# Causal attention of a transformer layer on one Trainium2 chip: products in groups of four tiles, rope products on half the rows, and a fixed table for the work between them

## The diff under test

Scores and weighted sums go in quads of four steps: four score products, then four rope products, then the four steps of weighted sums of the quad before, then a fixed slot of the next head's work. A rope product takes only the 64 rows of its head. Half of k's rope tiles lie in rows 0 to 63 and half in rows 64 to 127 (halves 0, 1, 1, 0 in a quad), and a DMA copies q's rope into the other 64 rows (`A_QX`). Scores use four PSUM banks, weighted sums one pair instead of two. The order of the projections differs (q's first, k's last), and the norm of k takes 12 products. GpSimd issues the weight loads of the head after next behind the first four steps of a head. The zeroing of k's rope rows falls away, and the squares for k's norm read 512 columns of rope at a time from two buffers. The diff, cut:

```diff
     elif h == NH - 1:
-        order = qn + kn[:2] + nq + kn[2:] + v[:1] + nk + v[1:]
-    elif qr:
-        order = qr[:1] + kn + qr[1:] + nk + qn + v[:1] + nq + v[1:]
+        order = qn + kn[:3] + nq + kn[3:] + v[:1] + nk + v[1:]
     else:
-        order = kn + qn[:1] + nk + qn[1:] + v[:1] + nq + v[1:]
-    size = {"kn": (4, 216), "qn": (12, 216), "qr": (12, 216), "v": (16, 57), "nk": (8, 110),
-            "nq": (8, 110)}
+        order = (qr[:1] + kn[:2] + qn[:1] + qr[1:] + qn[1:] + kn[2:3] + nq + kn[3:] + v[:1] + nk
+                 + v[1:])
+    size = {"kn": (4, 216), "qn": (12, 216), "qr": (12, 216), "v": (16, 57), "nk": (12, 55),
+            "nq": (8, 80)}
     return [(kind, at, t, *size[kind]) for kind, at, t in order]
...
+SLOTS = ((("qr", 12),), (("kn", 4), ("kn", 4)), (("qn", 12),), (("qr", 12),), (("qn", 10),),
+         (("qn", 2), ("qn", 12)), (("qn", 12), ("kn", 4)), (("nq", 8), ("kn", 4), ("v", 16)),
+         (("nk", 12), ("v", 16), ("v", 16)), (("v", 16),))
+SLOTS_LAST = ((("qn", 10),), (("qn", 2), ("qn", 5)), (("qn", 7), ("qn", 3)), (("qn", 9),),
+              (("qn", 6),), (("qn", 6), ("kn", 4)), (("kn", 4), ("kn", 4)), *SLOTS[7:])
+O_NEED = (2480, 1500, 2480, 2150, 1500, 2480, 2150, 2150, 1500, 1000)
...
         def sync_load_kr(e, h):
 
+
             b = h % 2
-            e.dma_start(B(A_KR[b], 2048, 64 * b, 64 * b + 64),
-                        kr_spill[64 * h:64 * h + 64, :]).then_inc(S[f"kr_in{b}"], 16)
+            rows = kr_spill[64 * h:64 * h + 64, :].rearrange("p (g b t) -> p g b t", b=4, t=128)
+            for half in range(2):
+                dst = B(A_KR[b], 1024, 64 * half, 64 * half + 64).rearrange(
+                    "p (g b t) -> p g b t", b=2, t=128)
+                src = rows[:, :, 1:3, :] if half else rows[:, :, 0:4:3, :]
+                e.dma_start(dst, src).then_inc(S[f"kr_in{b}"], 16)
+
+        def sync_swap_q(e, h):
+
+            b = h % 2
+            e.wait_ge(S["pj_ev"], (place(h, "qr") if h == 0 or h % 2 == 0 else
+                                   place(h - 1, "qr")) + 1)
+            if h >= 2:
+                e.wait_ge(S["s_pe"], NS * (h - 1))
+            src, dst = (64, 0) if b else (0, 64)
+            for half in range(2):
+                e.dma_start(B(A_QX[half], 1024, dst, dst + 64),
+                            B(A_QR[(h // 2) % 2] + 1024 * half, 1024, src, src + 64)).then_inc(
+                                S[f"qx_in{b}"], 16)
...
             for h in range(NH):
-                e.wait_ge(S["pj_pe"], G_BASE[h + 1])
-                if h + 2 < NH:
-                    pool_load_head(e, h + 2)
-                if h == NH - 2:
-                    pool_load_ow(e, 14)
-                    pool_load_ow(e, 15)
                 for n, (qg, j, r) in enumerate(STEPS):
                     if j >= 4 * qg:
                         st = NS * h + n
@@ -531,6 +543,13 @@
                         dg = B(A_P + 512 * (st % NP) + 128 * r, 128)
                         e.tensor_tensor(dg, dg, B(O_KEEP, 128), ALU.mult).then_inc(
                             S["mask_rdy"], 1)
+                    if n == 3:
+                        e.wait_ge(S["pj_pe"], G_BASE[h + 1])
+                        if h + 2 < NH:
+                            pool_load_head(e, h + 2)
+                        if h == NH - 2:
+                            pool_load_ow(e, 14)
+                            pool_load_ow(e, 15)
...
             pe_scores(e, 0)
+            for piece in FILL_FIRST:
+                pe_proj(e, *piece)
             for h in range(NH):
-                for n in range(NS):
-                    st = NS * h + n
-                    if st + 1 < NS * NH:
-                        pe_scores(e, st + 1)
-                    for piece in FILL[h][n]:
+                for n in range(NQ):
+                    quad = NQ * h + n
+                    if quad + 1 < NQ * NH:
+                        pe_scores(e, quad + 1)
+                    norm = [p for p in FILL[h][n][:1] if p[1] in ("nk", "nq")]
+                    for piece in norm:
+                        pe_proj(e, *piece)
+                    for st in range(4 * quad, 4 * quad + 4):
+                        pe_pv(e, st)
+                    for piece in FILL[h][n][len(norm):]:
                         pe_proj(e, *piece)
                     if h == NH - 1:
                         for g, k in O_FILL[n]:
                             pe_first_out(e, g, k)
-                    if st >= 1:
-                        pe_pv(e, st - 1)
-            for g, k in O_FILL[NS]:
-                pe_first_out(e, g, k)
-            pe_pv(e, NS * NH - 1)
...
-        def pe_scores(e, st):
-            h, n = divmod(st, NS)
-            qg, j, r = STEPS[n]
-            b = h % 2
-            if n == 0:
-                e.wait_ge(S["pj_ev"], max(place(h, "qn"), place(h, "kn"),
-                                          place(h, "qr") if h == 0 else 0) + 1)
-            if st >= 2:
-                e.wait_ge(S["exp_act"], st - 1)
-            o, w = 128 * r, 512 - 128 * r
-            q0 = 512 * qg + o
-            e.matmul(PB(st % 2, o, w), B(A_KN[b] + 128 * j, 128),
-                     B(A_QN[b] + q0, w), start=True, stop=False, skip_group_check=True)
-            e.matmul(PB(st % 2, o, w), B(A_KR[b] + 128 * j, 128),
-                     B(A_QR[(h // 2) % 2] + q0, w), start=False, stop=True,
-                     skip_group_check=True).then_inc(S["s_pe"], 1)
+        def pe_norm_sum(e, kind, b, bank, turn, t, size):
+
+            rows = (32 * t, 32 * t + 32)
+            if turn == 0:
+                own = A_SK + 1024 if kind == "nk" and t < 2 else A_SQ
+                return e.matmul(PB(bank, 0, 512, *rows), B(O_ONES, 32), B(own + 512 * t, 512),
+                                start=True, stop=False, skip_group_check=True)
+            if kind == "nq":
+                return e.matmul(PB(bank, 0, 512, *rows), B(O_OH + 32 * b, 32),
+                                B(A_SQ + 2048 + 512 * t, 512), start=False, stop=True,
+                                skip_group_check=True)
+            sq = B(A_SK + 256 * t, 256)
+            if turn == 1:
+                return e.matmul(PB(bank, 128, 256, *rows), B(O_OH + 32, 32), sq, start=False,
+                                stop=False, skip_group_check=True)
+            out = PB(bank, 0, 512, *rows).rearrange("p (b t) -> p b t", t=128)[:, 0:4:3, :]
+            return e.matmul(out, B(O_OH, 32), sq.rearrange("p (b t) -> p b t", t=128),
+                            start=False, stop=True, skip_group_check=True)
+
+        def pe_scores(e, quad):
+
+
+            for st in range(4 * quad, 4 * quad + 4):
+                h, n = divmod(st, NS)
+                qg, j, r = STEPS[n]
+                b = h % 2
+                if n == 0:
+                    e.wait_ge(S["pj_ev"], max(place(h, "qn"), place(h, "kn"),
+                                              place(h, "qr") if h == 0 else 0) + 1)
+                if st >= 4:
+                    e.wait_ge(S["exp_act"], st - 3)
+                o, w = 128 * r, 512 - 128 * r
+                e.matmul(PB(st % 4, o, w), B(A_KN[b] + 128 * j, 128),
+                         B(A_QN[b] + 512 * qg + o, w), start=True, stop=False,
+                         skip_group_check=True)
+            for st in range(4 * quad, 4 * quad + 4):
+                h, n = divmod(st, NS)
+                qg, j, r = STEPS[n]
+                b = h % 2
+                if n == 0:
+                    e.wait_ge(S[f"kr_in{b}"], 32 * (h // 2 + 1))
+                    e.wait_ge(S[f"qx_in{b}"], 32 * (h // 2 + 1))
+                o, w = 128 * r, 512 - 128 * r
+                half = (0, 1, 1, 0)[j % 4]
+                k = A_KR[b] + 256 * (j // 4) + (0, 0, 128, 128)[j % 4]
+                rows = (64 * half, 64 * half + 64)
+                q = A_QR[(h // 2) % 2] + 512 * qg if half == b else A_QX[qg // 2] + 512 * (qg % 2)
+                e.matmul(PB(st % 4, o, w), B(k, 128, *rows), B(q + o, w, *rows), start=False,
+                         stop=True, skip_group_check=True).then_inc(S["s_pe"], 1)
...
-            if j == 0 and gen >= 2:
-                e.wait_ge(S["at_ev"], gen - 1)
+            if j == 0 and gen >= 1:
+                e.wait_ge(S["at_ev"], gen)
...
-                m = e.matmul(PB(2 + 2 * (gen % 2) + i // 2, 129 * (i % 2), 129),
+                m = e.matmul(PB(4 + i // 2, 129 * (i % 2), 129),
...
             dve_bias(e, 0)
+            for num, kind, whose, part, _, end, size in FILL_FIRST:
+                dve_proj(e, num, kind, whose, part)
             for h in range(NH):
-                for n in range(NS):
-                    st = NS * h + n
+                for n in range(NQ):
+                    dve_gen(e, NQ * h + n)
                     for num, kind, whose, part, _, end, size in FILL[h][n]:
                         if end == size:
                             dve_proj(e, num, kind, whose, part)
```

(134 more changed lines are left out.)

## The program it belongs to

```python
x = hidden_states                                   # (8, 2048, 2048)
n = layernorm(x)
q = rmsnorm(n @ q_a_w, q_a_ln_w) @ q_b_w            # 16 heads of 128 + 64
kv_raw = n @ kv_a_w
kv_latent = rmsnorm(kv_raw[..., :512], kv_a_ln_w)
k_rope = kv_raw[..., 512:].reshape(B, T, 16, 64)    # 64 rope features a head
k_nope, v = split((kv_latent @ kv_b_w).reshape(B, T, 16, 256), 2)
k = concatenate([k_nope, k_rope])                   # 192 features a head
scores = where(causal, q @ k^T / sqrt(192), min)
x = x + (softmax(scores) @ v).reshape(B, T, 2048) @ o_w
n = layernorm(x)                                    # then 32 experts of rank 16, top 2
sc = n @ Wr^T
m = one_hot(top_k(sc, 2)).sum()
g = softmax(sc) * m; g = g / (g.sum() + 1e-8)
out = sum over experts of g * ((n @ U) @ V)
x = x + out * (0.9 + 0.2 * (g @ sigmoid(attr @ Wa[0])))
```

## Where the time went without the edit

| what | value |
|---|---|
| median time of 3 runs | 1472.47 us |
| time of the profiled execution | 1471.71 us |
| its span (slowest core) | 1470.3 us |
| spans of the 8 cores | 1466.3 to 1470.3 us |
| mean granted TensorE clock | 0.997 to 0.999 |
| TensorE (PE) busy | 1440.3 us, 98% |
| TensorE weight loads (PEld) | 778.5 us, 53% |
| VectorE (DVE) busy | 700.0 us, 48% |
| ScalarE (ACT) busy | 521.9 us, 35% |
| GpSimd (POOL) busy | 169.0 us, 11% |

### Its profile

How to read it: one execution, slowest core, us unless ns; L and a number is a source line. 1 busy time by engine, 2 the same in 40 slices (tenths; PEclk the granted TensorE clock), 3 DMA queues, 4 the chain that set the end, 5 groups by cost and what they waited for, 6 DMA issues and landing times.

```text
span 1470.3 us, 28811 instructions; the slowest of 8 cores (1466.3 to 1470.3 us)
## 1 busy us (share of the span) xinstructions
PE 1440.3 (98%) x9839; PEld 778.5 (53%) x10019; DVE 700.0 (48%) x1441; ACT 521.9 (35%) x919; POOL 169.0 (11%) x358
## 2 busy tenths in 40 slices
PE   8999999999999999999999999999999999999998
PEld 6454444444456565556655665555655444444443
DVE  4566213433544544445344444445342555555555
ACT  4333121111155555555555555555556000000001
POOL 3000000000212211212102111121121000000000
PEclk9999999999999999999999999999999999999999
DMA  9965541000882211222122220212269576567523
GB/s 213 225 182 159 112 96 29 1 0 1 132 134 48 37 30 31 41 48 37 22 38 37 52 37 16 44 37 41 42 138 175 117 177 151 152 146 179 137 80 101
DMA packets 139018, 127.66 MB, mean 87 GB/s; under 512 B 115840, under 2 KB 120064, under 8 KB 132992
## 3 DMA queue, kind: packets, MB, share of 16 engines
q1 hardware_dynamic: 125392, 82.67, 22.2%
q0 software_dynamic: 13488, 43.14, 17.8%
HBM read 115.70 MB, written 29.36 MB: 99 GB/s over the span
## 4 chain that ended last, share of the span: by engine, by line
PE 93%; DMA 3%; issue 1%; DVE 1%; ACT 1%; DVEq 0%; POOL 0%; ACTq 0%; POOLq 0%
PE PS L655 20%; PE PS L866 17%; PE PS L803 14%; PE PS L912 9%; PE PS L890 9%; PE PS L888 7%; PE PS L860 4%; PE PS L742 4%; PE PS L855 4%; PE PS L833 3%; DMA AB<-wab 2%; PE PS L871 1%; PE PS L789 1%; PE PS L669 1%; PE PS L638 0%
## 5 line engine op out<-in xcount | busy, mean ns | idle before, releaser
L1372 ACT ACTIVATE AB<-PS,AF 128x512 bf16<-128x512 f32 (+3 forms) x640 | 396.7, 623 | 328.1 <-PE PS L890 309.6
L655 PE MATMUL PS<-AB 128*128 128x512 bf16 x1455 | 323.1, 380 | 4.7 <-DMA AB<-wab 2.4
L866 PE MATMUL PS<-AB 128*128 128x512 bf16 x1134 | 307.7, 379 | 1.6 <-DVE AB L1193 0.6
L655 PEld LDWEIGHTS PS<-AB 128*128 128x128 bf16 x1488 | 145.5, 98 | 177.6 <-issue 5.7
L912 PEld LDWEIGHTS PS<-AB 128*128 128x128 bf16 x2176 | 166.9, 98 | 127.5 <-issue 18.1
L912 PE MATMUL PS<-AB 128*128 128x129 bf16 x2176 | 228.2, 220 | 0.1
L890 PE MATMUL PS<-AB 128*128 128x512 bf16 (+3 forms) x623 | 215.6, 346 | 3.9
L803 PE MATMUL PS<-AB 128*128 128x512 bf16 x942 | 214.7, 379 | 0.9
L888 PE MATMUL PS<-AB 128*128 128x512 bf16 (+3 forms) x566 | 194.0, 343 | 0.7 <-ACT AB L1372 0.5
L1193 DVE TENSOR_TENSOR AB<-PS,AB 128x512 bf16<-128x512 f32 x96 | 66.4, 692 | 255.1 <-PE PS L866 255.1
L532 POOL TENSOR_TENSOR AB<-AB 128x128 bf16<-128x128 bf16 x256 | 114.3, 451 | 579.2 <-ACT AB L1372 578.3
(11 more groups left out here) (111 smaller groups left out, 1093.9 us busy)
## 6 DMA issues: line engine op xcount, KB each, us to landing
AB<-x SPq DMA_DIRECT2D x28, 1024.0 KB, 8.5
out<-AB SPq DMA_DIRECT2D x14, 1024.0 KB, 6.0
AB<-wab POOLq DMA_DIRECT2D x24, 512.0 KB, 13.2
AB<-ow POOLq DMA_DIRECT2D x16, 512.0 KB, 25.1
attn_spill<-AB SPq DMA_DIRECT2D x64, 128.0 KB, 2.4
AB<-qbn POOLq DMA_DIRECT2D x16, 384.0 KB, 9.5
AB<-x POOLq DMA_DIRECT2D x4, 1024.0 KB, 30.8
AB<-kvb POOLq DMA_DIRECT2D x16, 256.0 KB, 7.8
```

Source lines behind the costliest of these rows:

```text
L655: m = e.matmul(PB(n % NBA), B(s + 128 * k, 128), B(HT(g, k), 512), start=(k == 0), stop=(k == 15), skip_group_check=True)
L866: m = e.matmul(PB(bank), B(w + 128 * k, 128), QLAT(part, k), start=(k == 0), stop=(k == size - 1), skip_group_check=True)
L1372: e.activation(B(A_P + 512 * (st % NP) + o, w), PB(st % 2, o, w), ACT.Exp, bias=F(F_NB + h % 2, 1), scale=SCALE).then_inc(S["exp_act"], 1)
```

## Forecast, written ahead of the run

The prediction took TensorE's streaming time to bound attention: 1472 us less 50 for paired rope products plus 5 for extra norm products and waits at joints made 1427 us, 8 times in 10 between 1410 and 1452.

## Measured

New time over old: 0.9856, so faster.

The changed kernel is faster by 1.4%: its time over that of the kernel before is 0.9856 (95% interval 0.984 to 0.9873), 21 us of 1472. The forecast was 1427 us, 45 us less than before, with 1410 to 1452 us as its range. The two runs counted took 1448.58 and 1452.78 us, at the range's upper edge; runs in which the cores of a die show a lower granted clock than the others (1479.03 and 1691.52 us here) are left out, here and in all that follows. The profiled run took 1448.58 us, span 1447.0 us, against 1470.3 before.

The account below looks back on a forecast made before the run.

Parts of the forecast that it names:

- What bounds the kernel: Attention stage: TensorE bounds it, busy 357.09 of 360 us, so what counts is how long TensorE streams.
- Two rope products on different halves of the rows overlap: Rope products of attention: 64-row neighbours run at the same time; perfect pairs halve 117 us over 16 heads, saving 58 us.
- the price of the pairs: Rope pairs: 80 ns a norm product against an ideal 54, so pairs at 1.7 to 1.8 times, 50 us gained, not 58.
- Waits at the joints: Quads' joints: other work covers the four exps' 2.8 us in most slots, not a head's last; 3 us lost.
- Four more products in the norm of k: Each norm of k: four products more cost 0.15 us a head, 2 us in all.
- The strongest rival: Rope products: different row halves don't overlap, nothing is saved, some 0.1 us of waits in each of 160 quads makes 1488 us.

## Looking back

### Why the prediction was wrong

**What bounds the kernel: right.** TensorE's stream of products did, before and after; it is busy 359.99 of 360 us in the attention of the changed kernel, and the changes of its steps from start to start add up to the change of the span (the sum below).

**Two rope products on different halves of the rows overlap: right, and better than forecast.** The second starts 4 ns behind the first. Less what the step out of each group costs extra, the rope products take 3.8 us a head (4.73 less ten times 0.09) instead of the 7.35 of products of the same widths one after the other, which is 57 us over 16 heads, nearly the whole of the ideal saving of 58. The Trainium skill, "TensorE: Matmul & The Clock Gate", Part 3, states starts 4 ns apart for products on different row groups; the trace agrees. With all four rope products on the same half the kernel took 1501.82 us; the changed kernel with one v product moved, which left its time as it was, took 1452.4 us on the same chip: the overlap is real and worth 49 us in the end.

**The term that was mis-sized: the price of the pairs.** The forecast gave 8 us for it (58 ideal, 50 expected), read from four norm products on column groups that took 0.32 us instead of 0.22, and booked as imperfect overlap. It is hardly a loss of overlap but a fixed one: 96 ns at each change from full to half rows and 92 ns at each change back, one of each in each of 160 quads, 30 us. With the rope products back on all 128 rows, in the same quads, the steps at both joints were 216 ns instead of 312 and 308, and the kernel took 1473.7 us against 1475.0 of the original on that chip; with four changes in a quad instead of two and as many pairs it took 1483.4 and 1486.6 us, over 30 us more than with two. This is the main cause of the small gain: pairing saves 57 us and the changes of shape give 30 back. The Trainium skill, "TensorEngine Tiling (Array Packing)", Key Properties, states "Mode switching requires drain"; the traces agree in that the first weight load of the new shape comes only 0.31 us behind the start of the product ahead, whose steady step is 0.216, where other loads come ahead of time: they measure 0.1 us.

The trace of the kernel before held this number. Here is its timeline with the weight loads, around the norm sums that the forecast used:

```profile
699.12 0.38 PE L866 MATMUL PS<-AB 128*128 128x512 bf16 x1
699.43 0.12 PEld L871 LDWEIGHTS PS<-AB 128*32 128x32 bf16 x8 [0.42 <-issue]
699.43 0.61 PE L871 MATMUL PS<-AB 128*32 128x512 bf16 x8
...
699.98 0.10 PEld L912 LDWEIGHTS PS<-AB 128*128 128x128 bf16 x1 [0.42 <-issue]
699.98 0.23 PE L912 MATMUL PS<-AB 128*128 128x129 bf16 x1
```

The full product ahead of the sums takes 0.31 us until they start instead of 0.216, and eight sums take 0.55 us: 0.22 to 0.23 for the first four, 0.32 for the last four, which stand ahead of a change of shape. The forecast had looked at the last four alone, averaged them to 80 ns, and so missed both the step in and that the extra doesn't scale with the products.

**Waits at the joints, 3 us forecast: there, but too small and with another cause.** The second quad of each head but the first waits 0.35 us for exps, 5.5 us in all, and 1.4 us fall into the first head: 7.0 us, where the kernel before has 2.2 us of waits ahead of its scores. The forecast expected them in the last slot of a head, for want of work to cover the exps. They come because the bound of the exponent is ready too late: with 0.9 us of v products moved into that slot the first exp of a head still started 0.20 us behind the bound, and the time stayed (1452.4 us).

**The last head: missed.** It gained nothing: from its first score to its last weighted sum it took 39.5 us, against 37.9 before. TensorE waits 2.6 us in it on this core, 1.7 us for the transposed load of the first rows of attention (0.5 to 1.7 us over the eight cores) and 0.9 us for VectorE to add the residual (on all eight). The kernel before has neither wait. That the first output products now stand too early for their inputs is the likely reason; no run moved them. The timeline of the changed kernel (the bracket is the idle time by modelled ends):

```profile
1090.99 0.59 PE L808 MATMUL PS<-AB 128*128 128x512 bf16 x2
1093.11 0.59 PE L808 MATMUL PS<-AB 128*128 128x512 bf16 x2 [1.52 <-DMA AB<-attn_spill]
1094.43 0.38 PE L808 MATMUL PS<-AB 128*128 128x512 bf16 x1 [0.73 <-DVE AB L1113]
```

**Four more products in the norm of k, 2 us forecast: no cost.** Norm sums take 1.10 us a head before and after: where the norm of k had eight sums of 512 columns it has four of 512 and eight of 256. And a norm now stands straight behind the rope products, so one change of shape serves both where the norm alone had a way in and a way out; that takes 2.8 us away.

The sum, on the core whose starts were taken: -57 us for the pairs, +30 for the changes of shape, -3 for the norms' own ways in, +5 for the waits on exps, +3 in the last head, and -2 for the rest (not traced further) make -24, and its span fell from 1468.0 to 1444.3 us. The times of the slowest core fell by 21 us.

**The other side.** The strongest rival, no overlap at all and 0.1 us lost in each quad, was put at 1488 us. With all rope products on one half of the rows the kernel is this case, and took 1501.8 us: the loss is no wait but two changes of shape, 0.19 us a quad.

### What to carry to other kernels

Before packing small products beside full ones, count the changes of shape, not only the products: here each cost 0.1 us, so a full quad of 512 columns gained 0.23 us of the 0.43 that pairing offers, and in groups of two the pairs were a loss (1483 us, against 1474 on full rows). Put products of small shapes in as long a row as the PSUM banks allow, and next to each other. In a stretch where an engine seems fully busy, read the steps from start to start and the idle time of the weight loads; the busy share shows neither.

### What the runs showed of the hardware that was not expected

- A change between 128 rows and 64 rows, or between full columns and column groups of 32, exposes the next weight load: 312 ns instead of 216 after a 512-column product, 152 instead of 56 after one of 128 columns. The cost is the same for both widths. From 64 rows straight to 32-column groups it was 306 ns, one change and not two. Where only two products on 64 rows stood between full ones, the way back took 319 ns instead of 308.
- Products on the same 64 rows with new weights each follow at 216 ns. The Trainium skill, "TensorE: Matmul & The Clock Gate", Part 3, has in its list of what overlaps that weight loads overlap with running products only when the row group differs, and speaks above it of loads pulled ahead into a background weight buffer as well. Here they overlap on the same rows too, full or half, so the sentence of the list does not hold here, and the measurement decides.
